# Head outputs by picked identity columns, layer 0 projections paired on 64 rows, and another order of pieces in a two-layer transformer kernel

**Profile.** The page is one execution under the profiler, slowest core; times in us unless marked ns, Lnnn a source line. Parts: engine busy times, 40 slices in busy tenths (PEclk is TensorE's granted clock), DMA queues, the critical chain, the costliest instruction groups (busy, mean ns, idle before and its releaser), DMA issues. The chain is left out here.

```text
span 1022.5 us, 18144 instructions
## 1 busy us (share of the span) xinstructions
PE 909.9 (89%) x6651; PEld 437.6 (43%) x6651; DVE 697.2 (68%) x2088; ACT 571.7 (56%) x833; POOL 159.3 (16%) x132
## 2 busy tenths in 40 slices
PE   6687899899998998998989899899999899899965
PEld 2112234434344343443544535454544445355443
DVE  5765475666756766668567666777778786857576
ACT  2486866566666666667556364464646455555411
POOL 1100002113021030210201202111102020112110
PEclk9699999999999999999999979999999999999988
DMA  7120222211222112220230402204040404031200
GB/s 251 53 76 8 83 84 84 94 47 38 94 83 94 48 37 94 84 93 1 65 113 17 160 1 71 85 17 140 17 141 16 141 2 155 2 107 39 74 1 23
DMA packets 51735, 72.36 MB, mean 71 GB/s; under 512 B 3284, under 2 KB 49148, under 8 KB 49340
## 3 DMA queue, kind: packets, MB, share of 16 engines
q1 hardware_dynamic: 51356, 69.71, 20.9%
q10 hardware_dynamic: 288, 1.45, 0.4%
HBM read 53.90 MB, written 17.26 MB: 70 GB/s over the span
## 5 line engine op out<-in xcount | busy, mean ns | idle before, releaser
L482 ACT ACTIVATE prob<-ps 128x1024 f32<-128x1024 f32 (+3 forms) x512 | 423.8, 863 | 211.4 <-PE ps L1070 111.1
L1088 PE MATMUL ps<-prob,vals 128*32 128x512 f32 (+3 forms) x2048 | 236.9, 535 | 4.6 <-DVE o_sb L793 2.9
L1070 PE MATMUL ps<-q_st,k_st 32*128 32x512 f16 (+3 forms) x1024 | 145.6, 349 | 26.1 <-ACT prob L482 19.0
L893 DVE SCALAR_TENSOR_TENSOR work<-work,ps 128x512 f32<-128x512 f32 x136 | 93.3, 686 | 101.8 <-ACT work L537 101.1
L537 ACT ACTIVATE work<-ps 128x512 f32<-128x512 f32 x136 | 81.3, 598 | 135.5 <-PE ps L1211 133.5
L1232 PEld LDWEIGHTS ps<-down,work 128*128 128x128 f32 x1088 | 141.5, 194 | 19.1 <-issue 2.7
L1232 PE MATMUL ps<-down,work 128*128 128x128 f32 x1088 | 144.9, 279 | 0.9 <-POOL work L450 0.9
L1209 PE MATMUL ps<-f_hi,up_hi 128*128 128x512 f16 x272 | 106.0, 390 | 20.1 <-DVE x_mix L824 9.1
L450 POOL TENSOR_TENSOR work<-work 128x512 f32<-128x512 f32 x56 | 74.0, 1322 | 317.4 <-DVE work L899 299.1
L1070 PEld LDWEIGHTS ps<-q_st,k_st 32*128 32x128 f16 x1024 | 40.6, 91 | 180.7 <-ACT prob L482 103.6
L450 POOL TENSOR_TENSOR work<-work,gate_cols 128x512 f32<-128x512 f32 x50 | 65.4, 1308 | 271.8 <-DVE work L899 271.8
(11 more groups left out here) (179 smaller groups left out, 932.6 us busy)
## 6 DMA issues: line engine op xcount, KB each, us to landing
k_st<-k_rows SPq DMA_DIRECT2D x16, 512.0 KB, 4.0
q_st<-q_rows SPq DMA_DIRECT2D x16, 512.0 KB, 3.8
work<-g_rows SPq DMA_DIRECT2D x4, 2048.0 KB, 7.7
gate_cols<-g_rows SPq DMA_DIRECT2D x4, 2048.0 KB, 7.3
work<-g_rows SPq DMA_DIRECT2D x4, 1536.0 KB, 6.6
gate_cols<-g_rows SPq DMA_DIRECT2D x3, 1536.0 KB, 6.7
k_rows<-khi SPq DMA_DIRECT2D x32, 128.0 KB, 2.4
q_rows<-qhi SPq DMA_DIRECT2D x32, 128.0 KB, 3.4
```

The lines of the kernel that those rows point to most:

```text
L482: A(prob[:, j % 3, 2 * half:2 * half + 2, q0:SEQ], ps[:, 2 * half:2 * half + 2, q0:SEQ], ACT.Exp, scale=SCORE_SCALE[layer]).then_inc(sems[ ...
L893: V.scalar_tensor_tensor(u[:, k % 2, :], th[:, k % 2, :], 1.0, ps[:, AB, :], ALU.add, ALU.mult).then_inc(a_read, 1)
L1070: last = mm(ps[:, hh, q0:SEQ], k_st[head, own, g, kb * P:(kb + 1) * P], q_st[head, own, g, q0:SEQ], start=True, stop=not layer)
L1088: last = mm(ps[32 * hh:32 * hh + 32, OB, q0:SEQ], vh, prob[:, j % 3, hh, q0:SEQ], start=kb == 0, stop=kb == NT - 1)
```

**Timings so far.**

| | before |
|---|---|
| time, median of 3 (lowest, highest) | 1026.93 us (1019.56, 1027.75) |
| profiled execution: its time, its span | 1024.52 us, 1022.5 us |
| TensorE busy (matmul) | 909.9 us, 89%, 6651 instructions |
| TensorE weight loads, beside the matmuls | 437.6 us, 43% |
| VectorE busy | 697.2 us, 68%, 2088 instructions |
| ScalarE busy | 571.7 us, 56%, 833 instructions |
| GpSimd busy | 159.3 us, 16% |
| mean granted TensorE clock, share of full speed | 0.975 |

**Task.**

```python
x = x + L0_attn(layernorm(x))   # latent attention, 16 heads of 8
x = x + L0_ffn(layernorm(x))    # 8 experts, top 2, and 2 shared
x = x + L1_attn(layernorm(x))   # causal, ternary weights, 16 heads on 4 key/value heads
x = x + L1_ffn(layernorm(x))    # 6 experts, top 2, and 1 shared

def L0_attn(x):
    ct_q  = x @ Wd_q + bd_q                                   # 64 wide
    ct_kv = x @ Wd_kv + bd_kv                                 # 64 wide
    query = heads(ct_q @ Wu_q + bu_q) + heads(rope(ct_q @ Wq_r + bq_r))
    key   = heads(ct_kv @ Wu_k + bu_k) + heads(rope(x @ Wk_r + bk_r))
    value = heads(ct_kv @ Wu_v + bu_v)
    return softmax(query @ key.T / scale) @ value @ Wo + bo
```

**Modification.** Head outputs: the 16 transposes of 128 x 128, in two pieces of eight, become 16 products in one piece; the moving operand is a view of the identity that picks 9 of each 32 columns, so 36 columns each come out, and two token blocks lie in one bank. VectorE divides two blocks at a time. Projections of layer 0: each uses 64 rows of the latents and weights; the key's product is put beside the query's first rope product, and the second rope product beside the values'. The tables PLAN and SPECIAL are rewritten.

```diff
 PLAN = dict(
     weights=(
-        {4: "w_split", 24: "w_ternary", 29: "w_turn"},),
+        {8: "w_split", 19: "w_ternary", 31: "w_turn"},),
     prepare=(
-        {2: "a_stats", 5: "a_norm", 8: "a_turn", 9: "a_latent", 11: "a_rope_k", 12: "a_key",
-         13: "a_split_k a_value", 15: "a_rope_q a_query", 19: "a_split_q", 21: "a_norms", 24: "a_peak",
-         27: "a_flag", 31: "a_shift"},
+        {2: "a_stats", 5: "a_norm", 9: "a_turn", 10: "a_latent", 12: "a_rope_k", 13: "a_key", 15: "a_split_k",
+         20: "a_value", 22: "a_query", 25: "a_split_q", 27: "a_norms", 29: "a_peak a_flag", 31: "a_shift"},
...
     gather=(
-        {0: "f_out01", 3: "f_out23", 5: "f_turn", 6: "f_project", 7: "f_stats", 10: "f_norm", 13: "f_split",
-         24: "f_logits f_scores", 26: "f_choose0 f_choose1", 30: "f_choose2", 31: "f_gates"},
-        {1: "f_out01", 2: "f_out23", 4: "f_turn f_rms f_project", 6: "f_stats f_norm", 22: "f_split",
-         26: "f_logits f_scores f_choose0 f_choose1", 28: "f_choose2", 31: "f_gates"}),
+        {4: "f_out", 6: "f_turn", 7: "f_project f_stats", 11: "f_norm", 14: "f_split", 17: "f_logits",
+         19: "f_scores", 24: "f_choose0", 28: "f_choose1", 31: "f_choose2 f_gates"},
+        {0: "f_out", 3: "f_turn f_rms", 4: "f_project", 7: "f_stats", 15: "f_norm", 17: "f_split", 20: "f_logits",
+         23: "f_scores", 24: "f_choose0", 26: "f_choose1 f_choose2", 30: "f_gates"}),
     experts=(
-        {0: "x", 6: "x", 17: "x", 18: "x x", 23: "x x", 24: "x", 26: "x", 29: "x", 31: "x_last"},
-        {4: "x", 5: "x", 8: "x", 12: "x", 18: "x", 24: "x", 25: "x", 30: "x_last"}))
+        {0: "x x x x x", 2: "x", 12: "x", 15: "x", 17: "x", 18: "x", 25: "x_last"},
+        {5: "x", 6: "x", 8: "x", 9: "x", 16: "x", 24: "x", 26: "x", 30: "x_last"}))
...
-                    def scale_out(i, b):
-                        from_, full, read, c = ((AB, a_full, a_read, "A"), (BB, b_full, b_read, "B"))[b % 2]
-                        dve.wait_ge(full, use(c, i, "f_out01" if b < 2 else "f_out23"))
-                        o = ps[:, from_, :].rearrange("p (h w) -> p h w", w=VW)
-                        link(V.reciprocal(rden[:, b, :], o[:, :, HD]))
-                        V.tensor_tensor(y_tok[:, b, :].rearrange("p (h d) -> p h d", d=HD), o[:, :, 0:HD],
-                                        rden[:, b, :][:, :, None].to_broadcast([P, HEADS, HD]), ALU.mult).then_inc(read, 1)
+                    def scale_out(i, half):
+                        from_, full, read, c = ((AB, a_full, a_read, "A"), (BB, b_full, b_read, "B"))[half]
+                        two = slice(2 * half, 2 * half + 2)
+                        dve.wait_ge(full, use(c, i, "f_out"))
+                        o = ps[:, from_, 0:2 * HEADS * VH].rearrange("p (t h d) -> p t h d", t=2, d=VH)
+                        link(V.reciprocal(rden[:, two, :], o[:, :, :, HD]))
+                        V.tensor_tensor(y_tok[:, two, :].rearrange("p t (h d) -> p t h d", d=HD), o[:, :, :, 0:HD],
+                                        rden[:, two, :][:, :, :, None].to_broadcast([P, 2, HEADS, HD]),
+                                        ALU.mult).then_inc(read, 1)
...
+                    pick = ident.rearrange("p (h d) -> p h d", d=VW)[:, :, 0:VH]
...
-                        for b in ((0, 1) if name == "f_out01" else (2, 3)):
+                        for b in range(NT):
                             for g in range(GROUPS):
-                                last = nc.tensor.transpose(ps[:, AB + b % 2, g * P:(g + 1) * P],
-                                                           o_sb[:, g, b * P:(b + 1) * P], ident[:])
-                            last.then_inc((a_full, b_full)[b % 2], 1)
+                                at_ = (b % 2 * GROUPS + g) * GH * VH
+                                last = mm(ps[:, (AB, BB)[b // 2], at_:at_ + GH * VH].rearrange("p (h d) -> p h d", d=VH), o_sb[:, g, b * P:(b + 1) * P], pick,
+                                          start=True, stop=True)
+                            if b % 2:
+                                last.then_inc((a_full, b_full)[b // 2], 1)
...
                                 elif name == "a_key":
-                                    free(i, name)
-                                    mm(ps[:, home(i, name, AB), :], w_ckv[:, 0, :], ctT[:], start=True, stop=True).then_inc(a_full, 1)
-                                elif name == "a_value":
-                                    free(i, name)
-                                    for b in range(NT):
-                                        last = mm(ps[:, home(i, name, BB), b * P:(b + 1) * P], tile(ctT, b), w_ckv[:, 1, :],
-                                                  start=True, stop=True)
-                                    last.then_inc(b_full, 1)
-                                elif name == "a_rope_q":
                                     if numbers[i] == 0:
                                         pe.wait_ge(second_loaded, 16)
                                     free(i, name)
-                                    mm(ps[:, home(i, name, AB), :], w_q[:, 1, :], ctT[:], start=True, stop=True).then_inc(a_full, 1)
-                                    mm(ps[:, home(i, name, BB), :], w_q[:, 2, :], ctT[:], start=True, stop=True).then_inc(b_full, 1)
+                                    mm(ps[:, home(i, name, AB), :], w_ckv[64:P, 0, :], ctT[64:P, :], start=True, stop=True)\
+                                        .then_inc(a_full, 1)
+                                    mm(ps[:, home(i, name, BB), :], w_q[0:64, 1, :], ctT[0:64, :], start=True, stop=True)\
+                                        .then_inc(b_full, 1)
+                                elif name == "a_value":
+                                    free(i, name)
+                                    mm(ps[:, home(i, name, BB), :], w_q[0:64, 2, :], ctT[0:64, :], start=True, stop=True)\
+                                        .then_inc(b_full, 1)
+                                    for b in range(NT):
+                                        last = mm(ps[:, home(i, name, AB), b * P:(b + 1) * P], ctT[64:P, b * P:(b + 1) * P],
+                                                  w_ckv[64:P, 1, :], start=True, stop=True)
+                                    last.then_inc(a_full, 1)
                                 elif name == "a_query":
                                     free(i, name)
-                                    mm(ps[:, home(i, name, AB), :], w_q[:, 0, :], ctT[:], start=True, stop=True).then_inc(a_full, 1)
+                                    mm(ps[:, home(i, name, AB), :], w_q[0:64, 0, :], ctT[0:64, :], start=True, stop=True).then_inc(a_full, 1)
```

More of the change, by code:

```diff
@@ L65 @@
     weights=(
-        {4: "w_split", 24: "w_ternary", 29: "w_turn"},),
+        {8: "w_split", 19: "w_ternary", 31: "w_turn"},),
     prepare=(
-        {2: "a_stats", 5: "a_norm", 8: "a_turn", 9: "a_latent", 11: "a_rope_k", 12: "a_key",
-         13: "a_split_k a_value", 15: "a_rope_q a_query", 19: "a_split_q", 21: "a_norms", 24: "a_peak",
-         27: "a_flag", 31: "a_shift"},
-        {1: "a_stats", 5: "a_norm", 7: "a_turn", 8: "a_qkv", 10: "a_square a_rms", 13: "a_rope a_gain",
-         20: "a_transpose a_split_k", 21: "a_split_q", 31: "a_shift"}),
+        {2: "a_stats", 5: "a_norm", 9: "a_turn", 10: "a_latent", 12: "a_rope_k", 13: "a_key", 15: "a_split_k",
+         20: "a_value", 22: "a_query", 25: "a_split_q", 27: "a_norms", 29: "a_peak a_flag", 31: "a_shift"},
@@ L73 @@
+        {0: "a_stats", 6: "a_norm", 8: "a_turn", 9: "a_qkv a_square a_rms", 14: "a_rope", 20: "a_gain",
+         21: "a_transpose a_split_k a_split_q", 24: "a_shift"}),
     gather=(
-        {0: "f_out01", 3: "f_out23", 5: "f_turn", 6: "f_project", 7: "f_stats", 10: "f_norm", 13: "f_split",
-         24: "f_logits f_scores", 26: "f_choose0 f_choose1", 30: "f_choose2", 31: "f_gates"},
-        {1: "f_out01", 2: "f_out23", 4: "f_turn f_rms f_project", 6: "f_stats f_norm", 22: "f_split",
-         26: "f_logits f_scores f_choose0 f_choose1", 28: "f_choose2", 31: "f_gates"}),
+        {4: "f_out", 6: "f_turn", 7: "f_project f_stats", 11: "f_norm", 14: "f_split", 17: "f_logits",
+         19: "f_scores", 24: "f_choose0", 28: "f_choose1", 31: "f_choose2 f_gates"},
@@ L82 @@
 SPECIAL = {
-    0: {0: "a_stats a_norm a_turn a_latent a_rope_k a_key a_rope_q a_split_k a_query a_split_q a_value a_norms a_peak "
+    0: {0: "a_stats a_norm a_turn a_latent a_rope_k a_key a_value a_split_k a_query a_split_q a_norms a_peak "
            "a_flag a_shift"},
-    1: {0: "a_stats", 1: "a_norm a_turn", 4: "w_split", 8: "a_latent a_rope_k a_key", 9: "a_split_k a_value",
-        12: "a_rope_q", 14: "a_query", 24: "w_ternary", 25: "a_split_q", 27: "a_norms", 29: "w_turn a_peak",
-        31: "a_flag a_shift"},
@@ L88 @@
[L88 to L109, removed]
+    1: {0: "a_stats", 2: "a_norm", 8: "w_split", 9: "a_turn", 10: "a_latent", 11: "a_rope_k",
```

(74 more changed lines are left out.)

**After the run.** The edit cost 4.2% of the run time.

The changed kernel is slower: 1066.02 us median of 4 runs (1060.53 to 1075.54) against 1023.25 us (1018.40 to 1027.75), a ratio of 1.042 with a 95% interval of 1.037 to 1.048. The profiled execution took 1075.54 us, its span is 1073.7 us, and its mean granted clock is 0.931 of full speed, where it was 0.975. Ratios leave out single runs that are over 1.5% slower than the fastest run of the same kernel.

The account below looks back on a forecast made before the run. The prediction took TensorE to bound the kernel, busy 909.9 of 1022.5 us. Its terms, -16 (pairing) +5 (head outputs) -3 (round trip) -2 (order), sum to about -16 us: 1011 us, range 987 to 1032.

Parts of the forecast that it names:

- TensorE bounds the kernel, and its work comes back nearly whole: Whole kernel: TensorE is busy 909.9 of 1022.5 us, about 112 us idle, so work taken off it returns nearly whole.
- The pairing saves 16 us: Layer 0 projections: products on disjoint halves of the rows run together, saving 2.0 us a batch, 16 us over eight batches.
- The head outputs lose 0 to 11 us: Head outputs: 16 products of 36 columns take 1.7 to 2.7 us a batch, transposes 2.0; 5 us lost as the middle.
- The round trip inside the piece gives 3 us back: Middle of the head outputs piece: a round trip, part of the 4.1 us of waits for y_tok, goes; 3 us back.
- The order is worth little: Layer 0 stretches: five expert pieces open each, few in its last third; worth nothing to a few microseconds, -2 in the sum.
- The strongest way to the slow side: Late rounds, experts bunched early: 19.0 us of waits on prob double, head outputs' loads cost 11 us; about 1040 us.

**Why the prediction was wrong.**

The prediction was 1011 us (987 to 1032), faster; the kernel takes 1066 us, 4.2% more than before (1.037 to 1.048). The main cause is TensorE's granted clock. The 16 transposes of the head outputs became 16 products of only 36 columns, in 32 passes with a full float32 weight load each. In or behind 11 of these 16 pieces the clock falls from 1.00 to 0.50 for 7 or 10 us, and TensorE's work there takes up to twice as long (eight value products 1.94 us instead of 1.06). In the profiled executions the clock withheld 26 us before and 74 us after, 49 us of it in these 11 stretches, and the span grew by 51 us. Streaming each pick three times, so that every pass has 108 columns behind the same load, brought the clock from 0.931 to 0.978 and the time from 1066 to 1035 us with no work taken away. This shows the cause: the same loads over the same time bring the clock down with 36 columns a pass and not with 108. What lets it hold at four of the 16 pieces even with 36 isn't shown.

Point by point:

- *TensorE bounds the kernel, and its work comes back nearly whole.* Right as to the bound: busy time rose by 55.8 us and the span by 51.2. But "work" was counted at a fixed clock. The kernel before had a mean clock of 0.975, and its trace has stretches at 0.50 (one, from 595 to 605 us, begins in a wait of 1.7 us). That the clock moves in this kernel could be seen there; that short passes behind loads bring it down could not.
- *The pairing saves 16 us.* The mechanism held: both products of a pair end in 1.13 us, the time of one. (Four products of 1.12 us and the values of 1.16 us make 5.6 us a batch, not the 5.3 us that were written; the saving doesn't hang on it.) On the old order alone, though, the pairing made the kernel 1.7% slower (1.2 to 2.3%): TensorE waited 24 us in three places for VectorE to read the two banks, and the clock, at 0.963, withheld 13 us more. In the new order it gained about 0.8% (1044 to 1031 us). The Trainium skill (TensorEngine Tiling (Array Packing), PSUM Bottleneck) says that tiling speeds up TensorE but not the reading of its results; the trace agrees, 1.1 us to fill two banks and 1.4 us to read them.
- *The head outputs lose 0 to 11 us.* This is the step that failed, twice. First in size. The estimate was 1.7 to 2.7 us a batch, 0.05 to 0.08 us for each of 32 passes with its load. At full clock the piece takes 3.76 us, so a pass takes (3.76 - 0.28) / 31 = 0.112 us (0.28 us is the length of the last one), and the sixteen pieces cost 16 x (3.76 - 2.18) = 25 us more than the transposes (1.09 us twice). The trace of the kernel before had this price in the eight transposes themselves, each with one load of the same size:

```profile
79.90 0.86 PEld L1185 LDWEIGHTS ps<-first,o_sb 128*128 128x128 f32 x8 [0.78 <-DVE o_sb L793]
79.90 1.09 PE L1185 MATMUL ps<-first,o_sb 128*128 128x128 f32 x8 [0.49 <-DVE o_sb L793]
```

That is (1.09 - 0.28) / 7 = 0.116 us a load and pass, and 32 of them are 3.7 us. By the Trainium skill (TensorE: Matmul & The Clock Gate, LDWEIGHTS), a load takes its columns divided by 1.2, in ns, an estimate of 107 ns for 128 columns; the trace agrees, with 112 ns a pass. (The bounds were also added up wrongly: 1.7 to 2.7 us against 2.0 us is 5 us won to 11 us lost, not 0 to 11 us lost.) Second, in kind: the sum had no term for the clock, the larger part. Against the same kernel with the old transposes, the head outputs cost about 35 us, though the transposes stand side by side there and wait 17 us that the new form doesn't, and 31 us of the 35 go when the columns are streamed three times.
- *The round trip inside the piece gives 3 us back.* It held: the wait on y_tok, 4.1 us before, is gone. Put side by side in every slot, the two old pieces wait 16.9 us for it.
- *The order is worth little.* Open. With the new order alone the kernel took 1044 us, 1.5% more, but up to 13 us of that can be the wait on y_tok, which the one-piece form doesn't have. An estimate from the kernel with the picks streamed three times, 9 us slower than before: 25 us for the passes, less 16 for the pairing and 4 for y_tok, leave some 4 us for the order.
- *The strongest way to the slow side: waits for ScalarE double, and the loads cost 11 us.* Not so. Those waits fell from 19.0 to 13.5 us; the added passes did cost more than this way allowed, 25 us. The time was on the slow side by another road.

**What to carry to other kernels.**

Price a small matmul by its weight load, not by its columns: with 36 columns behind a float32 load of 128, a pass took 0.112 us at full clock, and with 108 columns it took no longer. When TensorE bounds a kernel, read the granted clock of the stretch as well as the busy share: here 4 us in which TensorE looked fully busy, but streamed only 36 columns behind each load, were followed by 7 to 10 us at half clock, and extra columns, which look like waste, were the cheaper way (1035 against 1066 us). The plain transposes were as quick (1031 us). A pairing that fills two banks at once needs something else for TensorE to do while they are read.

**What the runs showed of the hardware that was not expected.**

- The clock falls with TensorE busy in every microsecond. Before the fall at 540 us the rows have 3.80 of 3.80 us busy, nearly all of it in passes of 36 columns with a load each, and 4.60 of 4.60 us ahead of these; the clock went from 2.4 to 1.2 GHz and came back 10 us later. The Trainium skill (TensorE: Matmul & The Clock Gate, The HAM clock gate) says that a gate sets the clock by how busy the array has been recently; by the profile's busy time, full before the fall, the trace doesn't bear that out. With 108 columns a pass and the same loads no fall followed.
- The fall outlasts its cause: in the layer 1 slots a piece of 3.8 us is followed by 7 to 10 us at half clock, through work that holds full clock elsewhere.
- The same piece doesn't always bring the clock down: in the changed kernel it held at 1.00 through and behind four of the 16, in the old order with the same piece behind none.
- Transposes of 128 x 128, eight in 1.09 us and sixteen in a row in each slot, did this far less: with them back in the changed kernel the clock was 0.969, and it fell behind them in two of 16 slots, for 3.4 us each.
